# Channel-gated sparsifier: mean difference as a reduce over pairs, control products in the even banks, first spread moved

## The edit

The channel maxima and the channel means are now kept side by side in one array of pairs, the means with their sign turned by the copy, and `differ` is a sum over each pair (`tensor_reduce`) in place of a subtraction of two arrays (`tensor_tensor`). The control products go into the even bank of `ps_gate`, wait no more for the last gates of their image, and are split around turn 1; the means' product goes into the even bank, between the two halves of `sum_x`. The first spread stands ahead of turn 5, the second behind turn 8. On VectorE the first `differ` stands ahead of the fourth `keep_tile`. On ScalarE the copy of the means stands ahead of the fourth square, the copy of the group sums behind the first gate values, and three of the first pool sums, instead of two, come after the last gate values; one stands ahead of the last `relu`.

```diff
-        cmax = sb("cmax", [P, NBLK])
-        means = sb("means", [P, NBLK])
+        max_and_mean = sb("max_and_mean", [P, NBLK, 2])
...
-        ps_means = small1[:, 16:16 + NBLK]
+        ps_means = small0[:, P + 4:P + 4 + NBLK]
...
-        ps_control_rows = ps_gate[:, 1, 0:C]
+        ps_control_rows = ps_gate[:, 0, 0:C]
...
-            def control_products(s):
-                pe.wait_ge(gated, NG * T * (s + 1))
-                for k in range(T):
+            def control_products(s, products):
+                for k in products:
...
                 turn(s, 0)
+                if s > 0:
+                    control_products(s - 1, range(0, 2))
                 turn(s, 1)
                 if s > 0:
-                    control_products(s - 1)
+                    control_products(s - 1, range(2, T))
                 turn(s, 2)
...
                 if s + 1 < B:
-                    sum_x(s + 1)
+                    sum_x(s + 1, range(0, 2))
+                turn_means(s)
+                if s + 1 < B:
+                    sum_x(s + 1, range(2, T))
                 turn(s, 3)
                 turn(s, 4)
                 if s + 1 < B:
-                    pe.wait_ge(row_mean_ready, s + 2)
-                turn_means(s)
-                if s + 1 < B:
                     group_stats(s + 1)
+                spread(s, 0)
                 turn(s, 5)
-                spread(s, 0)
                 turn(s, 6)
                 turn(s, 7)
+                turn(s, 8)
                 spread(s, 1)
-                turn(s, 8)
...
-                act.activation(means[:, :], ps_means, ACT.Identity).then_inc(means_ready, 1)
+                act.activation(max_and_mean[:, :, 1], ps_means, ACT.Identity, scale=-1.0).then_inc(means_ready, 1)
...
+                copy_means(s)
+                if has_next:
                     square_tile(s + 1, 3)
                     row_means(s + 1)
-                    copy_group(s + 1)
-                copy_means(s)
                 gate_values(s, 0)
                 if has_next:
+                    copy_group(s + 1)
                     relu(s + 1, RELU_ORDER[0])
...
                 gate_values(s, 2)
+                pool_sum(s, 0, 0)
                 if has_next:
                     relu(s + 1, RELU_ORDER[3])
-                for t in range(2):
-                    pool_sum(s, 0, t)
                 gate_values(s, 3)
-                for t in range(2, T):
+                for t in range(1, T):
                     pool_sum(s, 0, t)
...
-                dve.tensor_tensor(diff[:, c], cmax[:, c], means[:, c], ALU.subtract).then_inc(diffed, 1)
+                dve.tensor_reduce(diff[:, c], max_and_mean[:, c, :], AX.X, ALU.add).then_inc(diffed, 1)
...
-                    for t in KEEP_ORDER:
+                    for t in KEEP_ORDER[0:3]:
                         keep_tile(s - 1, t)
-                block_max(s, 3)
-                block_max(s, 4)
                 differ(s, 0)
-                block_max(s, 5)
+                if s > 0:
+                    keep_tile(s - 1, KEEP_ORDER[3])
+                for i in range(3, 6):
+                    block_max(s, i)
                 differ(s, 1)
```

More of the change, by code:

```diff
@@ L315, in spread, with sum_x @@
                 mm.then_inc(bb_rows, 1)
-            def sum_x(s):
-                for n, t in enumerate(LOAD_ORDER):
+            def sum_x(s, tiles):
+                for n in tiles:
+                    t = LOAD_ORDER[n]
                     wait_loaded(pe, s, t)
@@ L325, in sum_x @@
                                        skip_group_check=True, tile_position=(0, 32 * k))
-                mm.then_inc(sx_summed, 1)
+                if n == T - 1:
+                    mm.then_inc(sx_summed, 1)
             def group_stats(s):
@@ L349, in control_products @@
                                        tile_position=(0, first))
-                mm.then_inc(control_rows, 1)
+                if k == T - 1:
+                    mm.then_inc(control_rows, 1)
             def control_logits(s):
@@ L360, in _ @@
             pe.wait_ge(ident_ready, 1)
-            sum_x(0)
+            sum_x(0, range(T))
             group_stats(0)
@@ L410, in _ @@
                     count_fails(s + 1)
-            control_products(B - 1)
+            control_products(B - 1, range(T))
             control_logits(B - 1)
@@ L536, in _ @@
             dve.memset(ones[:, :], 1.0)
-            dve.memset(cmax[:, :], 0.0)
-            dve.memset(ps_gate[:, 1, :], 0.0)
+            dve.memset(max_and_mean[:, :, :], 0.0)
+            dve.memset(ps_gate[:, 0, :], 0.0)
             dve.memset(half_neg[:, :], -0.5)
@@ L618, in block_max @@
                 if i < NT - 1:
-                    ins = dve.tensor_reduce(cmax[:, 2 * i:2 * i + 2], ps_turn[:, n % 2, :, :], AX.X, ALU.max)
+                    ins = dve.tensor_reduce(max_and_mean[:, 2 * i:2 * i + 2, 0], ps_turn[:, n % 2, :, :], AX.X, ALU.max)
                 else:
-                    ins = dve.tensor_reduce(cmax[0:LAST_W, 2 * i:2 * i + 1], ps_turn[0:LAST_W, n % 2, 0, :], AX.X,
-                                            ALU.max)
+                    ins = dve.tensor_reduce(max_and_mean[0:LAST_W, 2 * i:2 * i + 1, 0], ps_turn[0:LAST_W, n % 2, 0:1, :],
+                                            AX.X, ALU.max)
                 ins.then_inc(t_read, 1)
```

## What the kernel has to compute

```
x: (32, 512, 56, 56) float32; g = group_norm(x), 32 groups
r = relu(g); r = where(max_hw(r) - mean_hw(r) < 0.5, 0, r)
bb = 1 - exp(-abs(max_c(r) - mean_c(r)))         # one gate per pixel
y = bb * r
pooled = mean_hw(y)                              # (32, 512)
control1 = sigmoid(pooled @ W1.T); control3 = relu(pooled @ W3.T)
control3 = where(control3 < 1, 1.2, control3)
out = x + where(y < control1 * control3 * max_hw(y), 0, y)
```

## The kernel as it stood

| | before |
|---|---|
| median of 3 runs | 1843.65 us (1841.15 to 1858.82) |
| profiled execution | 1854.51 us, span 1852.7 us |
| VectorE busy | 1558.0 us, 84% |
| TensorE busy | 1320.9 us, 71% |
| ScalarE busy | 1312.3 us, 71% |
| GpSimd busy | 609.2 us, 33% |
| DMA | 518.86 MB, mean 280 GB/s |
| granted TensorE clock | 0.814 of full |

### Profiler output for the unedited kernel

One profiled execution on the slowest core, in us unless ns is written; L12 is line 12 of the kernel. 1 busy time (PEld: TensorE's weight loads), 2 busy tenths in 40 slices (PEclk: granted clock), 3 DMA queues, 4 the chain that ended last, 5 costly groups with the idle time before them and its releaser, 6 DMA issues.

```text
span 1852.7 us, 45306 instructions
## 1 busy us (share of the span) xinstructions
PE 1320.9 (71%) x19616; PEld 1162.3 (63%) x19616; DVE 1558.0 (84%) x2192; ACT 1312.3 (71%) x1921; POOL 609.2 (33%) x446
## 2 busy tenths in 40 slices
PE   3777767687767687776677777677777777777761
PEld 3767656677665576665576666567666666665650
DVE  2698887898887888988888988887898987889987
ACT  6777777777776768777767777766787766677822
POOL 0044223444223443223443223443233443133430
PEclk8988888788887888888888777888887798788775
DMA  9179898898888889989989888988889987889863
GB/s 396 68 222 291 255 315 312 273 289 283 272 310 317 270 254 293 294 310 323 288 252 296 277 310 318 301 250 253 297 315 327 311 244 251 291 305 339 281 209 139
DMA packets 93418, 518.86 MB, mean 280 GB/s; under 512 B 10272, under 2 KB 10272, under 8 KB 93216
## 3 DMA queue, kind: packets, MB, share of 16 engines
q1 hardware_dynamic: 75360, 416.38, 56.1%
q0 software_dynamic: 17856, 99.56, 27.6%
HBM read 310.38 MB, written 205.52 MB: 278 GB/s over the span
## 4 chain that ended last, share of the span: by engine, by line
DVE 37%; PE 34%; POOL 13%; ACT 7%; issue 7%; DMA 1%; DVEq 1%; SPq 0%; ACTq 0%; POOLq 0%
PE ps_turn L287 12%; POOL xs L774 11%; DVE cmax L619 8%; DVE xs L636 7%; DVE xs L667 6%; DVE rs L667 6%; PE ps_gate L313 6%; PE ps_gate L322 5%; PE ps_gate L295 5%; DVE rs L636 4%; PE ps_gate L347 4%; ACT rs L448 3%; ACT xs L473 2%; DVE diff L629 2%; POOL rstd L753 1%
## 5 line engine op out<-in xcount | busy, mean ns | idle before, releaser
L619 DVE TENSOR_REDUCE cmax<-ps_turn 128x2 f32<-128x1024 f32 x384 | 465.9, 1219 | 180.4 <-PE ps_turn L287 179.8
L287 PE MATMUL ps_turn<-ident,xs 128*128 128x128 f32 (+1 forms) x1600 | 390.7, 334 | 259.7 <-DVE cmax L619 171.8
L765 POOL DMA_DIRECT2D xs<-in_x x124 | 111.3, 966 | 1003.8 <-DVE xs L667 902.4
L287 PEld LDWEIGHTS ps_turn<-ident,xs 128*128 128x128 f32 (+1 forms) x1600 | 233.5, 169 | 330.9 <-DVE cmax L619 214.5
L774 POOL TENSOR_TENSOR xs<-xs,rs 128x1568 f32<-128x1568 f32 x124 | 432.4, 3523 | 1.8 <-DVE rs L667 1.8
L313 PE MATMUL ps_gate<-ident,bb 128*128 128x128 f32 (+1 forms) x1600 | 298.9, 356 | 139.1 <-ACT bb L466 104.3
L313 PEld LDWEIGHTS ps_gate<-ident,bb 128*128 128x128 f32 (+1 forms) x1600 | 277.0, 264 | 163.8 <-DVE ymax_parts L636 114.4
L287 PE MATMUL ps_turn<-ident,rs 128*128 128x128 f32 (+1 forms) x1600 | 377.5, 325 | 3.1 <-issue 3.1
L422 ACT ACTIVATE scratch<-xs 128x3136 bf16<-128x3136 f32 x128 | 360.2, 2814 | 10.3 <-DMA xs<-in_x 2.7
L636 DVE CUSTOM_DVE_ANT_0 xs<-xs,ps_gate 128x768 f32<-128x768 f32 (+1 forms) x256 | 242.7, 957 | 29.6 <-PE ps_gate L313 29.4
L636 DVE CUSTOM_DVE_ANT_0 rs<-rs,ps_gate 128x768 f32<-128x768 f32 (+1 forms) x256 | 240.6, 959 | 30.4 <-issue 30.4
(11 more groups left out here) (80 smaller groups left out, 1129.1 us busy)
## 6 DMA issues: line engine op xcount, KB each, us to landing
xs<-in_x SPq DMA_DIRECT2D x260, 784.0 KB, 13.6
out<-xs SPq DMA_DIRECT2D x256, 784.0 KB, 8.2
xs<-in_x POOLq DMA_DIRECT2D x124, 784.0 KB, 11.0
rs<-in_L_conv_W SPq DMA_DIRECT2D x2, 1024.0 KB, 18.8
```

What stands on the lines that cost most here:

```text
L287: mm = pe.transpose(ps_turn[0:w, n % 2, b - 2 * i, P * t:P * (t + 1)], r_tile(s, t)[:, P * b:P * b + w], ident[:, :])
L619: ins = dve.tensor_reduce(cmax[:, 2 * i:2 * i + 2], ps_turn[:, n % 2, :, :], AX.X, ALU.max)
L765: pool.dma_start(half(x_tile(s - 1, t), h), dram_half(x_tiles, s - 1, t, h), accum_op=ALU.add).then_inc(x_added[(s - 1) % XR][t][h], 16)
```

## A guess before measuring

The prediction took VectorE, 84% busy, to bound most of an image. Thresholds about 2 us earlier, with loads then biting, were taken as 1.6 us an image: 31 x 1.6 = 50 us, so 1794 us, range 1758 to 1828 us.

## Timing with the edit

Change in run time: -3.3%.

The changed kernel took 1789.43 us (median of 4 runs, 1780.24 to 1794.61) against 1848.2 us for the kernel before in the same comparison (1841.15 to 1858.82): a ratio of 0.9672, with a 95% interval of 0.9606 to 0.9738. Its profiled span was 1778.4 us against 1852.7 us.

The account below looks back on a forecast made before the run.

Parts of the forecast that it names:

- The reduce frees about 93 us of VectorE, 2.9 us an image: On VectorE, the sum over pairs keeps near 0.17 us where the subtraction averaged 899 ns, freeing about 93 us.
- The pool sums leave the chain at the image's end: At the image's end, last gates start up to 3 us earlier; ScalarE gains 1.6 us, next thresholds come about 2 us earlier.
- The early first spread gives back 1.5 us: The first spread, 2.6 us, ahead of turn 5 delays the sixth maximum and gives back about 1.5 us in such an image.
- TensorE stood 4.05 us on a tile of the next image: At the image's end, TensorE's 4.05 us stand was read as the loads biting, with DMA engines 85 to 93% busy.
- The deduction for loads: Gain per image taken as 1.6 us, after thresholds about 2 us earlier, because the loads bite at the image's end.
- the term of about 2 us an image: The thresholds of the next image come about 2 us earlier, before the loads bite.

## Looking back

### Why the prediction was right, and where it was not

The forecast was 1794 us, in a range of 1758 to 1828 us; measured were 1789.43 us. **The main cause of the gain is in two waits taken off each image, and in TensorE being kept from halts that give them back.** First, the subtraction of the means read two inputs from SBUF and so stood still until the GpSimd addition then running ended: 115.0 us in 128 instructions. With one SBUF input it takes 159 ns at the median, and with the two inputs put back the changed kernel takes 1821.71 us instead of 1789.43 us. Second, ScalarE made two pool sums between the last relu and the last gate values: put back, 1831.25 us. But these two together, in the kernel before, brought only 1832.27 us against 1851.82 us, 0.9%, and TensorE's halts for its own instructions, inside the row of small matmuls for the sums of x, rose from 44.3 to 100.1 us. They pay in full only with TensorE's control products and the first group of pixels moved as well. Each of the four parts, undone alone, leaves 1.0 to 1.6% of the 3.3%.

Image by image, an image in which TensorE does not halt in that row took 54.3 us before and 51.8 us after; one with such a halt took 57.2 us before and 54.9 us after. There were 12 of these among 31 in the changed kernel, 13 before, 27 with the first two parts alone and 29 with the products put back.

- *The reduce frees about 93 us of VectorE, 2.9 us an image.* Right as to VectorE: its busy time fell by 97.1 us. The prediction read this from the durations, a subtraction that lasts to the end of a GpSimd instruction and reduces that do not; that the two SBUF inputs are what matters was shown afterwards: with the means read from PSUM instead, the subtraction never took over 163 ns. The Trainium skill says this in "SBUF — State Buffer", section "Who interferes with whom": a VectorE instruction with two SBUF inputs contends with a GpSimd instruction that reads SBUF, and `tensor_reduce` on trn2 never does. This case's traces agree on both: 3499 ns at most against 168 ns. But little of the 2.9 us arrived: 0.7 us an image with the reduce alone (1829.41 us against 1850.06 us), 1.0 us when it is taken back out of the changed kernel.
- *The pool sums leave the chain at the image's end, which brings the thresholds about 2 us earlier.* Right in kind, somewhat large: with two pool sums behind the relu again and none ahead of it, the kernel took 42 us more, 1.35 us an image.
- *The early first spread gives back 1.5 us.* Not seen as a loss. With the whole first group in its old place (spread, means and first difference) the kernel took 1828.57 us, 39 us more. The prediction priced the spread by itself and left out that the first gate values come earlier with it; the spread was not moved alone, so its own cost stays open.
- *TensorE stood 4.05 us on a tile of the next image, so the loads would bite next.* Wrong. That halt came with 9 matmuls of the row for the sums of x left, and loads are waited for at a tile's start, where 56 or a multiple are left. TensorE waited for loads 4 times, all at the first image: 11.4 us before and 11.5 us after. The 4.05 us were a wait for instructions: TensorE went on 1.3 us after a packet of its instruction queue had landed. The deduction for loads, from about 2 us to 1.6 us an image, had no such cause.
- *What the prediction did not price:* the control products. Put back, they cost 1824.5 us instead of 1789.43 us. TensorE then ran from the transposes through the products into 200 and 224 small matmuls without a pause, and halted inside the last 224, 102.0 us in all. With one wait added ahead of the second transpose turn, and the products still in their old place, the halts fell to 37.2 us and the kernel to 1792.78 us. So a pause at this point is enough to give the gain of the split, with no product done early.

That the total came out within 5 us is in part luck. The forecast took 50 us off 1843.65 us; measured were 58.8 us off 1848.2 us, 1.9 us an image. The sum ahead of the deduction for loads, 31 x 2 = 62 us, lies nearer. And neither sum had the halts or the products in it, without which the same two savings brought 20 us: the term of about 2 us an image arrived because of parts of the change that the prediction held for a cost or did not price.

What stays open is how a pause, or the split products, keeps TensorE from running out of instructions. The traces show that it waits for the next block of 256, and that 128 small matmuls use up a block in about 3.5 us; that a pause ahead of the row lets the queue get ahead is argued and not shown, and no run changed the number of small matmuls or the traffic beside the queue (the DMA engines were busy over 80% of the time). Why the kernel before, which has no such pause built in, lost only 44.3 us there is open too. So is why fewer halts brought next to nothing while the first group was in its old place: with the reduce, the pool sum and the split products, the halts were 42.1 us instead of 100.1 us, and the kernel took 0.9881 of the kernel before (0.9848 to 0.9914) instead of 0.9913 (0.9883 to 0.9943).

### What to carry to other kernels

Look at the greatest duration of a small VectorE instruction, not its median: 165 ns at the median hid 3.5 us. Where such an instruction reads two SBUF tensors beside GpSimd work, give it one SBUF input, by a reduce over pairs or by an operand left in PSUM. When two fixes that free different engines bring no more together than each alone, look for the engine that gives the time back. Tell its halts inside an unbroken row of instructions from waits on data by counting how many instructions are left and how many lie between two halts, and compare their ends with the landings on the instruction queue.

### What was not expected of the hardware

A wait added to TensorE's program, with no work removed or moved, made a kernel faster: 0.9711 (0.9657 to 0.9766) of the kernel before, where the same kernel without it stood at 0.9855 (0.9799 to 0.9911). Without that wait TensorE halted inside its row of small matmuls in 29 of 31 images, mostly for 2.3 to 4.7 us; the page counts 42 halts there, 23 with the wait and 19 with the split products. In all eleven traces the 228 halts of TensorE over 1 us without a releaser lie multiples of 256 recorded instructions apart, within one, and end 1.1 to 1.6 us after a 16 KB packet of the instruction queue has landed.
